# Gated delta-rule layer on one core: the state loop in tiles of one partition half's heads, with the state read ahead of the chunk product and 32-row delta products a tile later

## The edit

A tile is now a group and one partition half with all four head pairs, so prediction and state read of a tile use rows of one half. After the prediction the state is read first; the chunk product is added to it after half of a delta. The delta of tile n is made in tile n+1 (the last two together in the last tile), straight from `kend_t`, as products of 32 rows (one sequence each) in two halves, of which each has other sequences per partition half; the chunk product stands between the two. `kx` and its copies on GpSimd are gone, with the waits on them. `w` has three buffers. VectorE adds the delta of tile i-2 in its tile i, and the last two at the end. The last delta lies in the banks of the prediction and the values. The columns of `wv` and the heads at the output projection are reordered to fit.

```diff
-    nv, r, w = sb("nv", [P, 4, DV]), sb("r", [P, 4, DV]), sb("w", [P, 4, DV])
+    nv, r, w = sb("nv", [P, HP, DV]), sb("r", [P, HP, DV]), sb("w", [P, 3, HP, DV])
...
+    bd = [bank(6 + j, f"delta{j}", of_pairs(("leaf", "cross")[j]) + of_tiles("d")[:-1]) for j in range(2)]
+    last_bd = (bp, bv)
...
-            for i in range(TILES):
-                g, q = i // 2, i % 2
-                if nxt and i == TILES - 1:
-                    pool.wait_ge(kx_ready.sem, kx_ready.at(c, TILES - 1))
-                    early_differences(nxt, c)
-                    pool.wait_ge(d_ready.sem, d_ready.at(nxt, 2))
-                if i == 0:
-                    pool.wait_ge(bp.drained.sem, bp.emptied(c, f"kend{HP - 1}"))
-
-                    pool.wait_ge(tu_cleared.sem, tu_cleared.at(c, 1))
-                    if not later(c):
-                        pool.wait_ge(s_cleared, 3)
-                for j in range(2):
-                    if i:
-                        pool.wait_ge(bd[j].full.sem, bd[j].filled(c, f"d{i - 1}"))
-                    elif later(c):
-                        pool.wait_ge(bd[j].full.sem, bd[j].filled(c, f"d{TILES - 1}", 1))
-                settle(c)
-                for b4 in range(GB):
-                    part = slice(CH * b4, CH * b4 + CH)
-                    m = pool.tensor_copy(kx[part, :, b4, :], kend_t[part, g, 2 * q:2 * q + 2, :])
-                m.then_inc(kx_ready.sem, 1)
             if nxt:
-                pool.wait_ge(kx_ready.sem, kx_ready.at(c, TILES))
+                early_differences(nxt, c)
+                pool.wait_ge(d_ready.sem, d_ready.at(nxt, 2))
                 keep_h(nxt, c)
             if last:
-                pool.wait_ge(kx_ready.sem, kx_ready.at(c, TILES))
                 pool.wait_ge(zeroed, 16 * ZFILL)
                 head_on_pool(pool, last, room, "scatter", lambda: settle(c))
 
...
 
-                    if i:
-                        act.wait_ge(bd[1].full.sem, bd[1].filled(c, f"d{i - 1}"))
-                    act.activation(w[:, :, :].rearrange("p h v -> p (h v)"), bw.t[:, :],
+                    if i >= 3:
+                        spent = i - 2 if i % 2 else i - 3
+                        for j in range(2):
+                            act.wait_ge(bd[j].full.sem, bd[j].filled(c, f"d{spent}"))
+                    act.activation(w[:, i % 3, :, :].rearrange("p h v -> p (h v)"), bw.t[:, :],
                                    ACT.Copy).then_inc(bw.drained.sem, 1)
                 if i % 2 and 2 < i < TILES:
...
-        def predict(c, i, runs):
-
-            g, q = i // 2, i % 2
+        def state_emptied(c, g):
+
+            if g == NG - 1:
+                pe.wait_ge(bv.drained.sem, bv.emptied(c, "last", 1))
+            else:
+                for j in range(2):
+                    pe.wait_ge(bd[j].drained.sem, bd[j].emptied(c, f"d{2 * g + 1}", 1))
+
+        def predict(c, i):
+
+            g, h2 = i // 2, i % 2
+            rows = slice(DK * h2, DK * h2 + DK)
             pe.wait_ge(bp.drained.sem, bp.freed(c, f"p{i}"))
             if i == 0:
                 pe.wait_ge(kend_ready.sem, kend_ready.at(c, HP))
             if later(c):
-
-                for j in range(2):
-                    pe.wait_ge(bd[j].drained.sem, bd[j].emptied(c, f"d{i}", 1))
+                state_emptied(c, g)
             settle(c)
-            for hq in (0, 2, 1, 3):
-                hp, h2 = 2 * q + hq // 2, hq % 2
-                rows = slice(DK * h2, DK * h2 + DK)
-                if hq == 1:
-                    m.then_inc(row_step, runs.next())
-                    pe.wait_ge(row_step, runs.n)
+            for hp in range(HP):
                 for b4 in range(GB):
                     b = GB * g + b4
-                    m = pe.matmul(bp.t[CH * b4:CH * b4 + CH, DV * hq:DV * hq + DV],
+                    m = pe.matmul(bp.t[CH * b4:CH * b4 + CH, DV * hp:DV * hp + DV],
                                   kq_start[rows, hp, 0, CH * b:CH * b + CH], state[rows, hp, b, :],
                                   start=True, stop=True)
             m.then_inc(bp.full.sem, 1)
+
+        def read_state(c, i, runs):
+
+            g, h2 = i // 2, i % 2
+            rows = slice(DK * h2, DK * h2 + DK)
+            pe.wait_ge(by.drained.sem, by.freed(c, f"y{i}"))
+            settle(c)
+            for hp in range(HP):
+                for b4 in range(GB):
+                    b = GB * g + b4
+                    m = pe.matmul(by.t[CH * b4:CH * b4 + CH, DV * hp:DV * hp + DV],
+                                  kq_start[rows, hp, 1, CH * b:CH * b + CH], state[rows, hp, b, :],
+                                  start=(hp == 0), stop=False)
+            m.then_inc(row_step, runs.next())
+            return runs.n
+
+        def read_chunk(c, i, state_read):
+
+            g, h2 = i // 2, i % 2
+            pe.wait_ge(bw.drained.sem, bw.emptied(c, f"w{i}"))
+            pe.wait_ge(row_step, state_read)
+            settle(c)
+            for hp in range(HP):
+                for b4 in range(GB):
+                    part = slice(CH * b4, CH * b4 + CH)
+                    m = pe.matmul(by.t[part, DV * hp:DV * hp + DV], ab[part, hp, 1, 2 * g + h2, :], w[part, i % 3, hp, :],
+                                  start=False, stop=(hp == HP - 1))
+            m.then_inc(by.full.sem, 1)
+
+        def delta(c, n, phase, runs, first_half=0):
+
+            g, q = n // 2, n % 2
+            banks, name = (last_bd, "last") if n == TILES - 1 else (bd, f"d{n}")
+            if phase == 0:
+                for lb in banks:
+                    pe.wait_ge(lb.drained.sem, lb.freed(c, name))
+                pe.wait_ge(bw.drained.sem, bw.emptied(c, f"w{2 * g + 1}"))
+            else:
+                pe.wait_ge(row_step, first_half)
+            settle(c)
+            for j in range(2):
+                for x in range(2):
+                    for h2 in range(2):
+                        b4 = 2 * j + (h2 + phase) % 2
+                        part, hp = slice(CH * b4, CH * b4 + CH), 2 * q + x
+                        o = DV * (2 * (b4 % 2) + x)
+                        m = pe.matmul(banks[j].t[DK * h2:DK * h2 + DK, o:o + DV],
+                                      kend_t[part, g, hp, DK * h2:DK * h2 + DK], w[part, (2 * g + h2) % 3, hp, :],
+                                      start=True, stop=True)
+                if phase:
+                    m.then_inc(banks[j].full.sem, 1)
+            if phase == 0:
+                m.then_inc(row_step, runs.next())
+            return runs.n
 
...
+                g, h2 = i // 2, i % 2
                 if i < TILES:
                     if i + 1 < TILES:
                         values(c, i + 1)
                         head_on_tensor(pe, last, room, "rank", lambda: settle(c))
 
                     pe.wait_ge(bp.drained.sem, bp.emptied(c, f"p{i}"))
-                    if q == 0:
+                    if h2 == 0:
                         pe.wait_ge(ub_loaded[g % 2].sem, ub_loaded[g % 2].at(c, 64 * (g // 2) + 64))
                     pe.wait_ge(bw.drained.sem, bw.freed(c, f"w{i}"))
                     settle(c)
-                    for hq in range(4):
-                        m = pe.matmul(bw.t[:, DV * hq:DV * hq + DV], ub[:, g % 2, 4 * q + hq, :], r[:, hq, :],
+                    for hp in range(HP):
+                        m = pe.matmul(bw.t[:, DV * hp:DV * hp + DV], ub[:, g % 2, 2 * hp + h2, :], r[:, hp, :],
                                       start=True, stop=True)
                     m.then_inc(bw.full.sem, 1)
-                    if q and g:
+                    if h2 and g:
                         project(c, g - 1)
                     if i + 1 < TILES:
-                        predict(c, i + 1, runs)
-
-                    pe.wait_ge(bw.drained.sem, bw.emptied(c, f"w{i}"))
-                    pe.wait_ge(by.drained.sem, by.freed(c, f"y{i}"))
+                        predict(c, i + 1)
+
                     if last and i == 0:
                         pe.wait_ge(hd.rows.drained.sem, hd.rows.emptied(last, "ff"))
-                    settle(c)
-                    for hq in range(4):
-                        hp, h2, cols = 2 * q + hq // 2, hq % 2, slice(DV * hq, DV * hq + DV)
-                        for b4 in range(GB):
-                            part = slice(CH * b4, CH * b4 + CH)
-                            m = pe.matmul(by.t[part, cols], ab[part, hp, 1, 2 * g + h2, :], w[part, hq, :],
-                                          start=(hq == 0), stop=False)
-                    m.then_inc(row_step, runs.next())
-                    pe.wait_ge(row_step, runs.n)
-                    for hq in (0, 2, 1, 3):
-                        hp, rows = 2 * q + hq // 2, slice(DK * (hq % 2), DK * (hq % 2) + DK)
-                        cols = slice(DV * hq, DV * hq + DV)
-                        if hq == 1:
-                            m.then_inc(row_step, runs.next())
-                            pe.wait_ge(row_step, runs.n)
```

(103 more changed lines are left out.)

2 lines of the change are left out of this document (removed).

## The computation

```python
def step(carry, inp):
    s, mem = carry
    qt, kt, vt, sdt, abt, bbt = inp
    mem = DECAY * mem + sdt
    sur = jax.nn.sigmoid(SBETA * (mem - THR))
    hard = (mem > THR).astype(x.dtype)
    spike = sur + jax.lax.stop_gradient(hard - sur)
    mem = mem - spike * THR
    alpha = jax.nn.sigmoid(abt + alpha_spike * spike)
    beta = jax.nn.sigmoid(bbt[..., None] + jnp.sum(spike * beta_spike, axis=-1, keepdims=True))
    ...
    s = s * alpha[..., None]
    u = jnp.einsum('bhd,bhdv->bhv', kt, s)
    s = s - beta[..., None] * jnp.einsum('bhd,bhv->bhdv', kt, u)
    s = s + beta[..., None] * jnp.einsum('bhd,bhv->bhdv', kt, vt)
    out = jnp.einsum('bhdv,bhd->bhv', s, qt)
    return ((s, mem), out)
```

## Where the time went without the edit

| | |
|---|---|
| time, median of 3 runs | 1800.77 us (1798.72 to 1802.88) |
| profiled execution, span | 1799.2 us |
| TensorE matmul (PE) busy | 1444.8 us, 80% |
| TensorE weight load (PEld) busy | 957.8 us, 53% |
| VectorE (DVE) busy | 1269.3 us, 71% |
| ScalarE (ACT) busy | 634.5 us, 35% |
| GpSimd (POOL) busy | 352.3 us, 20% |
| mean granted TensorE clock | 0.858 |

### Its profile

One profiled execution on the slowest core, in us unless ns is written; L12 is line 12 of the kernel. 1 busy time (PEld: TensorE's weight loads), 2 busy tenths in 40 slices (PEclk: granted clock), 3 DMA queues, 4 the chain that ended last, 5 costly groups with the idle time before them and its releaser, 6 DMA issues. The chain is left out here.

```text
span 1799.2 us, 47324 instructions
## 1 busy us (share of the span) xinstructions
PE 1444.8 (80%) x18540; PEld 957.8 (53%) x18568; DVE 1269.3 (71%) x3341; ACT 634.5 (35%) x1342; POOL 352.3 (20%) x515
## 2 busy tenths in 40 slices
PE   2587989697978988797879888898879898975785
PEld 0352765365635654475536653575437663662675
DVE  5578578966887768866897688775886678444564
ACT  4330354123521353134422352135413442222574
POOL 1210131014200330014101420024101410110232
PEclk8568997899689977998889978998889869886898
DMA  8991001000010001000100001000100010003223
GB/s 253 328 270 29 8 8 32 12 14 20 9 24 22 5 20 31 19 8 20 32 0 22 23 8 24 22 5 20 31 18 14 13 26 13 13 20 105 74 77 129
DMA packets 128140, 81.99 MB, mean 46 GB/s; under 512 B 75185, under 2 KB 118513, under 8 KB 127922
## 3 DMA queue, kind: packets, MB, share of 16 engines
q1 hardware_dynamic: 124466, 69.94, 14.1%
q0 software_dynamic: 3456, 8.95, 1.5%
HBM read 27.72 MB, written 51.15 MB: 44 GB/s over the span
## 5 line engine op out<-in xcount | busy, mean ns | idle before, releaser
L792 POOL COPY kx<-kend_t 32x256 f32<-32x256 f32 x256 | 104.3, 407 | 782.1 <-PE ps L1369 763.6
L1304 PE MATMUL ps<-wv,ident 128*128 128x512 f32 x320 | 173.4, 675 | 10.6 <-DVEq L1683 10.6
L1760 DVE SCALAR_TENSOR_TENSOR state<-state,gam,ps 128x128 f32<-128x128 f32 x512 | 137.4, 341 | 44.7 <-PE ps L1369 39.8
L1702 DVE TENSOR_TENSOR nv<-ps,nrm 128x512 f32<-128x512 f32 x64 | 44.3, 692 | 137.6 <-PE ps L1221 137.4
L1369 PE MATMUL ps<-w,kx 128*64 128x128 f32 x2048 | 127.4, 278 | 0.0
L1672 DVE TENSOR_TENSOR nv<-kq,kq_blk 128x31 f32<-128x31 f32 (+15 forms) x248 | 115.6, 466 | 7.4 <-DVE kq L1665 1.4
L1304 PEld LDWEIGHTS ps<-wv,ident 128*128 128x128 f32 x320 | 67.6, 221 | 97.8 <-issue 81.0
L1369 PEld LDWEIGHTS ps<-w,kx 128*64 128x64 f32 x2048 | 111.9, 138 | 12.9 <-issue 12.9
L1547 DVE TENSOR_TENSOR kq_leaf<-kq,eleaf 128x1024 f32<-128x1024 f32 x32 | 41.9, 1310 | 92.2 <-ACT kq L888 92.0
L235 PE MATMUL ps<-eleaf,wf 128*128 128x512 f32 x112 | 66.3, 722 | 46.6 <-DVEq L1683 27.5
L1008 ACT ACTIVATE w<-ps 128x512 f32<-128x512 f32 x64 | 38.2, 597 | 172.2 <-PE ps L1325 172.2
(11 more groups left out here) (313 smaller groups left out, 3321.8 us busy)
## 6 DMA issues: line engine op xcount, KB each, us to landing
slot_d<-row SPq DMA_DIRECT2D x16, 2064.0 KB, 20.5
xin<-slot_d SPq DMA_DIRECT2D x39, 129.0 KB, 2.1
a_d<-yt SPq DMA_DIRECT2D x8, 512.0 KB, 2.6
kq_blk<-a_d SPq DMA_DIRECT2D x32, 128.0 KB, 2.8
u_d<-kq SPq DMA_DIRECT2D x8, 512.0 KB, 2.6
ub<-u_d SPq DMA_DIRECT2D x128, 32.0 KB, 1.9
wall<-in_w SPq DMA_DIRECT2D x8, 512.0 KB, 8.0
xt<-in_xT POOLq DMA_DIRECT2D x8, 256.0 KB, 3.4
```

Source lines behind the costliest of these rows:

```text
L792: m = pool.tensor_copy(kx[part, :, b4, :], kend_t[part, g, 2 * q:2 * q + 2, :])
L1304: pe.matmul(bw.t[:, :], ident[:, :], wv[:, 0:512], start=True, stop=True)
L1760: k = dve.scalar_tensor_tensor(out=state[:, hp, b, :], in0=state[:, hp, b, :], scalar=gam[:, hp, b:b + 1], in1=bd[j].t[:, DV * x:DV * x + ...
```

## On the chip

Run time went down by 3.3%.

The changed kernel takes 1741.93 us (median; 1736.94 to 1746.65) against 1801.83 us for the kernel before beside it: ratio 0.9668, 95% interval 0.9637 to 0.9699. It is faster by 3.3%, some 60 us, three times the 20 us of the forecast and outside its range.

A forecast was written before the change was run, and what follows sets the result against it. The prediction took TensorE to bound most tiles of the state loop, VectorE the late ones. Five tiles at 0.65 us less 0.7 gave 2.5 us a chunk, 20 us over 8 chunks: 1780 us, range 1755 to 1800.

The forecast's parts named there:

- The bound: State loop: TensorE sets the pace in most tiles; late in a chunk VectorE decides, with TensorE waiting 1.54 us for the residual.
- the delta's term: Delta's 32 weight loads in the state loop: 1.73 us could near 0.81, but only about 0.1 us a tile counted.
- The holes: TensorE's gaps between stages in a state-loop tile: removing or shrinking them was estimated to save 0.55 us a tile net.
- Five tiles of eight: Tiles of a chunk's state loop counted as taking the gain: 5 x 0.65 = 3.2 us a chunk.
- The charge at a chunk's end: Last two state updates follow the last delta; VectorE enters the next chunk up to 2 us later, 0.7 charged.
- The rival of the prediction: Delta waits for the later state update, 2.15 us exposed at each chunk's end: near 1810 us; slower overall given 0.13.
- GpSimd's copies: Padded copies on GpSimd: they ended no TensorE wait, so removing them gives nothing.

## Looking back

### Why the prediction was wrong in size

**Main cause.** The kernel went from 1801.83 to 1741.93 us because TensorE has less to do and fewer holes in the state loop. Two parts of about equal size do it: the delta's weight loads fell from 111.9 to 57.5 us, and TensorE's idle time before the loop's products from 112.0 to 58.4 us. Of these 108 us the state loops of the eight chunks gained 74.2, less 9.8 us lost outside them: 64.4 us between the two profiled spans. With three order waits a tile put back, the kernel took 1787.16 us; with each delta half made twice, so that its loads again took about the old time, 1763.53 us; with only the 32-row delta put into the kernel before, 1781.63 us. Put back one at a time, the two costs are 45 us (with 65 us more of TensorE's time, somewhat over the 54 that the change took out) and about 21 us by the medians (33 in the trace's loops, with 59 us of TensorE's time), which covers the 60 us that were gained.

**The bound was named rightly.** The prediction held that TensorE sets the pace in most tiles, and that late tiles wait for VectorE and ScalarE. A tile that waits for nobody went from 7.82 to 5.91 us, one behind VectorE's scan from 9.47 to 9.38. TensorE's idle time before the write products rose from 13.8 to 20.3 us, mostly for VectorE's residual.

**The failed step: the delta's term.** The prediction saw that the new delta, at the rate of the 32x32 loads, could fall far below 1.73 us, but counted "only about 0.1" us a tile for it. It fell to 0.91 us: 0.82 a tile. The trace before already bounded the price: with the same count of 32 loads, the chunk product (32x32) took 0.81 us and the delta (128x64) 1.73. A 32x64 product lies between them in size, and the measured 0.91 lies near the small one. For setting the term near the other end the prediction gave no reason. The Trainium skill, "TensorE: Matmul & The Clock Gate", section "Why this matters for your kernels", says that a product of 32 rows alone takes as long as one of 128 rows, and that the gain comes from tiles that run together. The trace agrees with the first half: one delta product has a median of 268 ns now and 273 before. Yet the loads follow each other every 28 ns (0.44 us for 16) instead of 54 (1.73 for 32); matmul ends are modelled in the profile, so the loads are the firmer sign. That tiles running together are the cause no run here isolates.

**The holes were undersized as well.** 0.55 us a tile was forecast net. The second tile of the chunk that was read has 0.36 + 0.20 + 0.36 + 0.35 + 0.20 = 1.47 us of holes from the prediction to the delta before, and 0.20 + 0.17 + 0.20 = 0.57 after: 0.90 less. The reason is that in this tile no boundary costs more than 0.20 us and one costs nothing: prediction and state read, which use the same rows, follow without any gap, and their 64 loads take 1.29 us instead of 4 x 0.37 = 1.48. With 0.82 and 0.19 that makes the 1.91 us of an unhindered tile, against 0.65 forecast. In two tiles of eight the boundary before the delta is longer (0.62 and 0.36 us).

**Five tiles of eight** was a fair count for what the other engines absorb: five times 1.91 us is 9.6 us a chunk, and the eight loops gained 74.2 us, 9.3 a chunk. In part that is luck, as the tiles do not split that way: in that chunk the second and fourth tile gave 1.91 and 1.73 us, the third 0.85, the fifth to seventh 1.54 together, and the first and the last, between which a delta moved, 3.17 together. In all, the loops took 69% of the 108 us that TensorE saved. Put back, the costs came through in like shares, 69% for the order waits and 56% for the delta half made twice.

**The charge at a chunk's end** does not show in the total. 0.7 us a chunk was set against the gain for the two state updates that now follow the last delta. The later end of VectorE is there as forecast. Before:

```profile
832.50 1.97 PE L1369 MATMUL ps<-w,kx 128*64 128x128 f32 x32
...
834.08 2.16 DVE L1760 SCALAR_TENSOR_TENSOR state<-state,gam,ps 128x128 f32<-128x128 f32 x8 [6.54 <-PE ps L1369]
```

and after:

```profile
810.55 1.15 PE L1246 MATMUL ps<-w,kend_t 32*64 32x128 f32 x32
...
811.25 4.22 DVE L1723 SCALAR_TENSOR_TENSOR state<-state,gam,ps 128x128 f32<-128x128 f32 x16 [6.28 <-PE ps L1246]
```

The last update ends 1.77 us after the last delta before and 3.77 after, in each of the eight chunks. But the work between loops, over seven boundaries, came to 835.1 us before and 833.1 after, and to 838.1 with two inner loops of the delta exchanged, which leaves the kernel's time the same. The charge, 4.9 us over seven boundaries, is no larger than that spread, so its size stays open. The rival of the prediction, a delta that waits for a state update one tile later, stayed small: 2.3 us of TensorE's time in all.

**GpSimd's copies** gave nothing that shows: VectorE's state update had a mean of 341 ns with them and 340 without, and removing them together with the old delta brought 21 us where TensorE's own saving in the loop is 32. No run removed the copies alone.

**Left open.** The first chunk's loop starts at 185.9 us instead of 177.4, after the transfers that fill the slots with empty rows. VectorE waits 12.34 us there for a transfer (3.23 before), the one into `kq_blk`. All the variants without the copies on GpSimd began between 183.0 and 186.5, also the one with the old value weights' load. Only one trace of the kernel before is there, so whether the change causes it is not settled, and no run was made for it.

### What to carry to other kernels

Before a change of product shape on TensorE is priced, look for a row of nearly the same shape in the same trace and take its time per load; here that row stood next to the one that was changed and would have given more than half of what the forecast missed (0.72 of 1.26 us a tile). Zero-padding small blocks to full rows cost TensorE time here (1.73 us a tile against 0.91), though another engine made the padding for free. Arrange tiles so that neighbouring products use the same rows and put independent work between a product and the one that must come after it, then check how much of the saving the next engine in the tile takes away: here about a third.

### What the runs showed of the hardware

A 32x64 product whose repetition follows at once, with the same weights and into the same place, took about 44 ns a load (1.43 us for 32); with the repetition eight products later it took 29 (0.94 for 32). Whether the weights or the place matter no run separates. Exchanging neighbours without a repetition changed nothing (0.48 and 0.45 us for 16).

The changed kernel's TensorE waits more and has less of its clock. The last stretch of a chunk of the changed kernel, in windows (busy us of each engine, granted clock before the two DMA columns):

```profile
798.00:801.00 3.00, 1.15 (x12) 0.85 (x8) 2.90 (x6) 1.14 (x3) 3.00 (x3) 1.00 0.00 0
801.00:804.00 3.00, 1.55 (x8) 1.58 (x9) 3.00 (x9) 0.65 (x2) 2.33 (x3) 0.77 0.00 0
804.00:807.00 3.00, 2.99 (x18) 2.80 (x17) 0.96 (x3) 0.60 (x1) 2.20 (x3) 0.66 0.25 88
807.00:812.00 5.00, 4.25 (x128) 3.47 (x128) 0.75 (x3) 3.16 (x8) 1.31 (x2) 1.00 0.36 109
```

After 1.82 and 1.48 us of waiting the clock fell from 2.4 to 1.2 GHz for part of two of these stretches (means of 0.77 and 0.66), and the projection took 2.84 us; at the full clock, earlier in this chunk, it takes 1.95. The kernel before shows the same in the last tile of three chunks, so the loss is not new, but it grew: over the eight loops the clock stood low for 20.4 us before and for 30.7 after. It stood low for 34.1 us with three order waits a tile put back and for 3.5 us with each delta product doubled in place, which points to TensorE's waits rather than to the kernel's pace; no run tests that by itself.
